# Log decays of a chunked selective scan: one f16 product of split running sums in place of two f16 products of masked steps

**Profiler page.** One profiled execution on the slowest core, in us unless ns is written; L12 is line 12 of the kernel. 1 busy time (PEld: TensorE's weight loads), 2 busy tenths in 40 slices (PEclk: granted clock), 3 DMA queues, 4 the chain that ended last, 5 costly groups with the idle time before them and its releaser, 6 DMA issues.

```text
span 1354.7 us, 43954 instructions; the slowest of 8 cores (1342.4 to 1354.7 us)
## 1 busy us (share of the span) xinstructions
PE 1217.7 (90%) x19080; PEld 867.2 (64%) x19080; DVE 791.6 (58%) x1360; ACT 655.9 (48%) x1526; POOL 409.6 (30%) x661
## 2 busy tenths in 40 slices
PE   4799999978989969889999999999799898788897
PEld 4677873445556845557897788534565586455587
DVE  3422247957764368985573123598487525799654
ACT  3344314456664447664434442245476545567451
POOL 5000000006655216665200000000176540477640
PEclk9799999988999979899979999999699999799999
DMA  6000000001000010004010000000100000100001
GB/s 111 1 1 1 1 1 1 0 1 27 4 4 2 3 25 4 4 15 60 3 48 1 1 1 1 0 1 0 26 4 4 3 3 2 26 4 4 3 3 47
DMA packets 33309, 15.24 MB, mean 11 GB/s; under 512 B 32288, under 2 KB 32864, under 8 KB 32992
## 3 DMA queue, kind: packets, MB, share of 16 engines
q1 hardware_dynamic: 31920, 12.14, 4.6%
q10 hardware_dynamic: 1200, 0.30, 0.1%
HBM read 6.10 MB, written 3.15 MB: 7 GB/s over the span
## 4 chain that ended last, share of the span: by engine, by line
PE 76%; DVE 12%; issue 5%; ACT 3%; SPq 2%; DVEq 1%; DMA 0%; ACTq 0%; POOL 0%; PEldq 0%
PE bank L977 9%; PE bank L709 7%; PE bank L697 7%; PE bank L920 6%; PE bank L885 6%; PE bank L864 5%; PE bank L906 5%; PE bank L960 5%; PE bank L757 4%; DVE arena L1477 4%; PE bank L786 3%; PE bank L999 2%; PE bank L719 2%; PE bank L545 2%; PE bank L727 2%
## 5 line engine op out<-in xcount | busy, mean ns | idle before, releaser
L1303 POOL TENSOR_TENSOR arena<-arena 128x96 f32<-128x96 f32 x256 | 125.5, 509 | 379.5 <-DVEq L349 379.5
L388 POOL TENSOR_TENSOR arena<-arena 128x384 f32<-128x384 f32 x128 | 147.0, 1149 | 115.8 <-ACT arena L1206 103.5
L1590 DVE TENSOR_TENSOR r<-a,tri 128x768 f16<-128x768 f16 x256 | 162.9, 638 | 2.8 <-PE bank L885 2.7
L1303 POOL TENSOR_TENSOR arena<-ecum,arena 128x96 f32<-128x96 f32 x256 | 118.7, 495 | 107.4 <-PE bank L960 91.8
L885 PE MATMUL bank<-r,after 128*128 128x384 f16 x512 | 134.2, 346 | 13.1 <-DVE arena L388 12.3
L1122 ACT ACTIVATE arena<-arena 96x256 f32<-96x256 f32 x256 | 136.9, 536 | 14.7 <-DVEq L349 14.7
L1074 ACT ACTIVATE arena<-bank,bias 128x384 f32<-128x384 f32 x144 | 83.7, 581 | 108.9 <-PE bank L697 105.6
L1639 DVE TENSOR_TENSOR arena<-arena,bank 96x512 f32<-96x512 f32 x64 | 63.9, 998 | 121.7 <-PE bank L977 121.5
L1456 DVE COPY arena<-bank 96x384 f32<-96x384 f32 x48 | 39.3, 818 | 158.5 <-PE bank L709 158.5
L1477 DVE SCALAR_TENSOR_TENSOR arena<-arena,wconv 96x1024 f32<-96x1024 f32 x88 | 112.2, 1280 | 24.7 <-ACT arena L1100 22.2
L977 PE MATMUL bank<-arena 32*32 32x128 f32 x3072 | 125.3, 271 | 0.0
(11 more groups left out here) (166 smaller groups left out, 1944.5 us busy)
## 6 DMA issues: line engine op xcount, KB each, us to landing
arena<-dec SPq DMA_DIRECT2D x4, 780.0 KB, 7.1
arena<-in_x SPq DMA_DIRECT2D x2, 1536.0 KB, 12.2
out<-arena SPq DMA_DIRECT2D x8, 384.0 KB, 3.0
arena<-in_x SPq DMA_DIRECT2D x2, 768.0 KB, 16.5
cst<-in_consts SPq DMA_DIRECT2D x1, 483.0 KB, 4.8
wbc<-in_wbc SPq DMA_DIRECT2D x1, 192.0 KB, 3.2
arena<-in_W2T ACTq DMA_DIRECT2D x1, 144.0 KB, 4.8
arena<-in_W ACTq DMA_DIRECT2D x1, 144.0 KB, 6.6
```

Of the source, the lines that this page charges most:

```text
L388: return eng.tensor_tensor(mk[:, c % WRING].rearrange("p (r t) -> p r t", r=R), decays, gm3[:, c, :].unsqueeze(1).broadcast_to((128, R, Q) ...
L1303: return tt(own_rows(c), rc(weight)[:, c, :].rearrange("p (g r) -> p g r", g=HALF).unsqueeze(3).broadcast_to((128, HALF, RH, N)), tok3[:, ...
L1590: v.tensor_tensor(r16[:, c % 2].rearrange("p k (t r) -> p k t r", r=R), a16[:, :, R * c:R * c + R].unsqueeze(2).broadcast_to((128, 2, Q, R ...
```

**Timings so far.**

| | before |
|---|---|
| median of 3 runs (lowest to highest), us | 1357.97 (1352.52 to 1368.01) |
| the profiled execution's own time, us | 1356.52 |
| its span on the slowest core, us | 1354.7 |
| spans of the eight cores, us | 1342.4 to 1354.7 |
| granted TensorE clock of the cores, share of full speed | 0.943 to 0.952 |
| PE / DVE / ACT / POOL busy | 90% / 58% / 48% / 30% |
| chain that ended last | PE 76%, DVE 12%, issue 5%, ACT 3% |
| L1590 VectorE, a over the mask, x256 | 162.9 us busy, mean 638 ns |
| L885 TensorE, log decays, x512 | 134.2 us busy, mean 346 ns |
| L388 GpSimd / VectorE, decays times G, x128 each | 147.0 / 69.6 us busy, mean 1149 / 544 ns |
| L1616 VectorE, inner part added to y (o = 1), x32 | 41.8 us busy, mean 1306 ns |
| L1122 ScalarE, u copied twice, x256 | 136.9 us busy, mean 536 ns |
| L1511 VectorE, mask on G, 128x512, x32 | 21.7 us busy, mean 688 ns |

**Reference program.**

```python
dt = jax.nn.softplus(dts + dtb)
decay = jnp.exp(dt * As)                      # As = -exp(A_logs), per direction and head
xu = dt[..., None] * us
def step(h, inp):
    dec, xu_t, b_t, c_t = inp
    h = dec[:, :, None, None] * h + xu_t[..., None] * b_t[:, :, None, :]
    y = jnp.einsum('bkdn,bkn->bkd', h, c_t)
    return (h, y)
```

**Modification.** The sum from s to t is written as a difference of running sums, P(t) - P(s). TensorE makes the running sums of eight chunks (a piece) in four copies on 24 partitions for each direction; ScalarE rounds them to f16 (`cums_in_half`) and VectorE keeps minus the f16 part, or minus the remainder, per row (`minus_parts`, all into `v16`). From `v16` VectorE lays out the two f16 operands of a piece, eight `tensor_scalar` operations of 128x512 (`lay_parts`): six for the right side, one per head, and two for the left side. Further rows of `v16` hold the step mask, scaled by 30000, so that pairs outside the triangle get a large negative sum. One f16 product of a chunk then gives all log decays. The operands of pieces 0 and 1 are laid before the loop, of pieces 2 to 7 inside it (`next_parts`, two operations in each of four of every eight chunks). a is clipped at -88 in eight parts, with four copies.

In the order o = 0 VectorE makes the product with G for all 64 chunks and GpSimd for none; in o = 1 they share as before. VectorE takes over the copies of u of every second chunk in o = 0 and of every fourth in o = 1 from ScalarE. Log decays now lie with the step innermost, (r t) where it was (t r). The other sums (`after`, `upto`, the heads') are kept, with other banks; `sums` moves behind the last products of G and begins with four 512-column products that fill four banks. `row_masks` sets up the factors once.

```diff
 VARCOL = 384
-SHARE = (2, 2)
+SHARE = (NC + 1, 2)
+UCOPY = (2, 4)
+PIECE = 8
+NPIECE = NC // PIECE
+KS = 4
+VR = KS * R
+CUMBANK = 4
+FLOOR = -88.0
+NEVER = 30000.0
 WARM1, WARM0, WARM2 = 2, 5, 8
 LN_EXP = "natural_log_exp_and_others"
 NEXTBC = 4
-EARLY, SUMS = 4, 6
...
-        after16 = sb("after16", 128, F16)
-        tri16 = sb("tri16", Q * R, F16)
+        steps16 = sb("steps16", Q, F16)
...
-        a16 = sb("a16", 2 * NC * R, F16)[:, :].rearrange("p (k n) -> p k n", k=2)
-        r16 = sb("r16", 2 * 2 * Q * R, F16)[:, :].rearrange("p (s k n) -> p s k n", s=2, k=2)
+        v16 = sb("v16", L, F16)
         rstds = sb("rstds", 4 * NBLK)[:, :].rearrange("p (i n) -> p i n", i=4)
...
-        dtraw, expn, onep, den, aclip = (take(NC * R, ring_at + k * NC * R) for k in range(5))
+        dtraw, expn, onep, den = (take(NC * R, ring_at + k * NC * R) for k in range(4))
+        aclip = take(NC * VR, ring_at)
+        h16 = take(PIECE * Q).bitcast(F16).rearrange("p (s n) -> p s n", s=2)
+        rhs16 = bct_flat[:, 0:PIECE * R * Q].bitcast(F16).rearrange("p (s i r t) -> p s i r t", s=2, i=PIECE, r=R)
+        lhs16 = bct_flat[:, PIECE * R * Q:].bitcast(F16).rearrange("p (s i d t) -> p s i d t", s=2, i=PIECE, d=2)
...
@@ -381,12 +405,24 @@
             if c >= ring:
                 eng.wait_ge(s, first + (c - (ring - 1)))
+        def u_on_dve(o, c):
+            return c % UCOPY[o] == 1
         def on_pool(o, c):
             return c % SHARE[o] == SHARE[o] - 1
         def weigh_g(eng, c, decays):
             return eng.tensor_tensor(mk[:, c % WRING].rearrange("p (r t) -> p r t", r=R), decays,
                                      gm3[:, c, :].unsqueeze(1).broadcast_to((128, R, Q)), ALU.mult)
+        def u_copied(eng, img, o, c):
+            dve_all = [NC // UCOPY[k] for k in range(2)]
+            n = (c - 1) // UCOPY[o] + 1
+            if u_on_dve(o, c):
+                eng.wait_ge(uc_dve, img * sum(dve_all) + sum(dve_all[:o]) + n)
...
+            def steps():
+                for d in range(2):
+                    mm(bank[0][64 + 32 * d:96 + 32 * d, 256:256 + Q], K["ident"][0:Q, 0:Q:2], K["tri"][0:Q, :],
+                           start=True, stop=True, skip_group_check=True)
...
@@ -814,14 +857,36 @@
                     def sums():
+                        pe.wait_ge(tok_out, img * (2 * NC // TB) + (o + 1) * (NC // TB))
+                        apart(pe)
+                        for k in range(CUMBANK):
+                            mm(bank[k][0:64, :], K["ident"][64:128, 0:64], cst[64:128, 0:512], start=True, stop=True, skip_group_check=True)
                         pe.wait_ge(aa_ready, img * 2 + (o + 1))
-                        mm(bank[7][:, 0:NC * R], K["after"], aa[:, :], start=True, stop=True).then_inc(cum_ready, 1)
-                        mm(bank[6][:, 0:NC * R], K["upto"], aa[:, :], start=True, stop=True)
-                        for h in range(R):
-                            for d in range(2):
-                                part = slice(Q * d, Q * d + Q)
-                                i = mm(bank[2 + d][0:C, 0:NC], headrow[part, h, :], rc(aa)[part, :, h], start=(h == 0), stop=(h == R - 1))
-                        i.then_inc(cum_ready, 1)
+                        apart(pe)
+                        mm(bank[7][:, 0:NC * R], K["after"], aa[:, :], start=True, stop=True, skip_group_check=True).then_inc(cum_ready, 1)
+                        for k in range(NPIECE):
+                            pe.wait_ge(clip_ready, (img * 2 + o) * NPIECE + (k + 1))
+                            if k >= CUMBANK:
+                                pe.wait_ge(v_ready, (img * 2 + o) * NPIECE + (k - CUMBANK + 1))
+                            apart(pe)
+                            for i in range(PIECE):
+                                c = PIECE * k + i
+                                for d in range(2):
+                                    j = mm(bank[k % CUMBANK][32 * d:32 * d + VR, i * Q:(i + 1) * Q], aclip[Q * d:Q * d + Q, c * VR:(c + 1) * VR],
+                                           K["tri"][Q * d:Q * d + Q, :], start=True, stop=True, skip_group_check=True)
+                            j.then_inc(cumt_ready, 1)
+                            if k == CUMBANK - 1:
+                                mm(bank[6][:, 0:NC * R], K["upto"], aa[:, :], start=True, stop=True, skip_group_check=True)
+                                pe.wait_ge(wsuf_ready, img * 2 + (o + 1))
+                                apart(pe)
+                                for h in range(R):
+                                    for d in range(2):
+                                        part = slice(Q * d, Q * d + Q)
...
                                 bc(o, b + 1)
                             tokens(b)
                         for b in range(EARLY, NC // CB):
-                            if b == SUMS:
-                                sums()
                             cb(o, b)
+                        sums()
...
@@ -874,16 +937,16 @@
                     def log_decay(c):
-                        pe.wait_ge(r_ready, n0 + (c + 1))
+                        k, i = divmod(c, PIECE)
+                        pe.wait_ge(parts_ready, (img * 2 + o) * NPIECE + (k + 1))
                         if c >= 2:
                             if on_pool(o, c - 2):
                                 pe.wait_ge(e_ready, n0 + (c - 1))
                             else:
                                 weighed(pe, img, o, c - 2)
-                        for k, part in enumerate((r16[:, c % 2, 0, :], r16[:, c % 2, 1, :])):
-                            i = mm(bank[2 + c % 2][:, 0:R * Q], after16[:, :], part, start=(k == 0), stop=(k == 1))
-                        i.then_inc(d_ready, 1)
+                        mm(bank[2 + c % 2][:, 0:R * Q], lhs16[:, k % 2, i].rearrange("p d s -> p (d s)"),
+                           rhs16[:, k % 2, i].rearrange("p r t -> p (r t)"), start=True, stop=True).then_inc(d_ready, 1)
...
-                    def copy_u_twice(c):
-                        reuse(act, ut_ready, n0, c, 4)
-                        ac(ud[0:C, c % 4], chunk(u4, o, c).unsqueeze(2).broadcast_to((C, HALF, 2, Q)),
-                           ACT.Copy).then_inc(uc_ready, 1)
+                    def copy_u(c):
+                        if not u_on_dve(o, c):
+                            reuse(act, ut_ready, n0, c, 4)
+                            ac(ud[0:C, c % 4], chunk(u4, o, c).unsqueeze(2).broadcast_to((C, HALF, 2, Q)), ACT.Copy).then_inc(uc_act, 1)
...
                         act.wait_ge(cum_ready, (img * 2 + o) * 2 + 1)
                         ac(wsuf[:, :], bank[7][:, 0:NC * R], ACT.Exp).then_inc(wsuf_ready, 1)
+                        for k in range(CUMBANK):
+                            cums_in_half(k)
                         act.wait_ge(cum_ready, (img * 2 + o) * 2 + 2)
-                        ac(dec[0:C, 1:SLOT], bank[2][0:C, 0:NC], ACT.Exp)
-                        ac(dec[0:C, SLOT:SLOT + NC], bank[3][0:C, 0:NC], ACT.Exp)
+                        ac(dec[0:C, 1:SLOT], bank[7][0:C, NC * R:NC * R + NC], ACT.Exp)
+                        ac(dec[0:C, SLOT:SLOT + NC], bank[6][0:C, NC * R:NC * R + NC], ACT.Exp)
                         ac(ecum[:, :], bank[6][:, 0:NC * R], ACT.Exp).then_inc(cum_exp, 1)
+                        for k in range(CUMBANK, NPIECE):
+                            cums_in_half(k)
+                    def cums_in_half(k):
+                        act.wait_ge(cumt_ready, (img * 2 + o) * NPIECE + (k + 1))
+                        if k >= 2:
+                            act.wait_ge(v_ready, (img * 2 + o) * NPIECE + (k - 1))
+                        ac(h16[0:64, k % 2], bank[k % CUMBANK][0:64, :], ACT.Copy).then_inc(h_ready, 1)
                     if o == 0:
...
@@ -1203,7 +1277,7 @@
                         if on_pool(o, c):
                             if c >= WRING:
                                 weighed(act, img, o, c - WRING)
-                            ac(ee[:, c % WRING, :].rearrange("p (r t) -> p r t", r=R), d.rearrange("p (t r) -> p r t", r=R), ACT.Exp).then_inc(e_ready, 1)
+                            ac(ee[:, c // 2 % 2, :], d, ACT.Exp).then_inc(e_ready, 1)
                         else:
...
                 dve.wait_ge(folded, 1)
+                own(v.tensor_copy(steps16[64:128, :], bank[0][64:128, 256:256 + Q]))
                 own(v.tensor_copy(lin[0:C, :], bank[0][0:C, 0:C]))
                 own(v.tensor_tensor(out0[0:C, :], bank[1][0:C, 0:1], b2[0:C, :], ALU.add))
...
+            def row_masks():
+                X = mybir.AxisListType.X
+                v.tensor_copy(v16[64:128, :].rearrange("p (c t) -> p c t", c=NC), steps16[64:128, :].unsqueeze(1).broadcast_to((64, NC, Q)))
+                own(v.tensor_tensor(kind.rearrange("p k r -> p (k r)"), K["ident"][:, 0:VR], K["ident"][:, 32:32 + VR], ALU.add))
+                v.tensor_reduce(kinds[:, :], kind, X, ALU.add)
+                for d in range(2):
```

(132 more changed lines are left out.)

**Effect.** Change in run time: +4.3%.

The changed kernel takes 1416.51 us (median of 4 runs, 1414.26 to 1425.68) against 1358.29 us: 1.0434 times the kernel before, 95% interval 1.0357 to 1.0511. It is slower by some 4%; the prediction was 1338 us, range 1314 to 1366.

The account below looks back on a forecast made before the run. TensorE was taken to pace the rows' loop, VectorE to bound the columns' loop too. Loops gain 42 us, first spreads 3 less masks, stages lose about 21: 1358 - 42 - 3 + 21 = 1334, called 1338 us, range 1314 to 1366.

Parts of the forecast that it names:

- the stage between a and the chunk loop: Before each chunk loop, 9.1 us from a to the loop: estimated 5 us more, four times, 20 us lost.
- a gain of 42 us in the chunk loops: Chunk loops: 64 x 0.14 + 64 x 0.19 = 21 us saved per image, 42 us for two.
- told as waits of VectorE: Stage before the loop: VectorE's operations stand in series, partly waiting for TensorE and ScalarE, within the 5 us more.
- VectorE's series: Stage before the loop: sixteen VectorE operations of about 0.3 us (clips, splits, laid pieces) in place of three.
- The strongest way to slower that was named: f16 layout operations take 0.7 us, VectorE bounds both loops, stages grow 10 us: 1378 us; slower by over 1%, chance 0.15.
- 0.17 was forecast: Chunk loops: TensorE loses one of two f16 products, 0.50 us falling to 0.33, so 0.17 us a chunk.
- TensorE still leads, at about 1.29 us: Rows' loop: VectorE stays near its old load and TensorE sets the pace, 1.43 us a chunk falling to about 1.29.
- the 1.35 us forecast for columns: Columns' loop: VectorE falls by some 0.3 us and the loop goes to about 1.35 us a chunk.
- The 1.54 us that the prediction took for columns before: Columns' loop before the change: 1.54 us a chunk, with VectorE hardly waiting and bounding it too.
- The masks set up once: Setting up the masks once was put at a cost of 1 or 2 us.

**Why the prediction was wrong.**

The change made the kernel 4.3% slower (1.0434, interval 1.0357 to 1.0511) where 1.5% faster was forecast.

**The main cause is the stage between a and the chunk loop.** It grew from 9 to 11 us to 24 to 26 us, four times, 58.8 us in sum, where the whole span of the median core grew by 57 us. The prediction did see that this stage would grow and that all engines await it, but put 5 us on it each time, 20 us in all; it grew by 14.7 us each time. These 39 us, and a gain of 42 us in the chunk loops that did not come, account for the 78 us between forecast and result. The terms of the stage that were mis-sized:

- *The products that fill four banks were not in the sum at all.* They stand behind the last products of G in TensorE's order, those ended at 303.2 us, and a was ready at 302.7 us: so all of the 7.0 us lay on the path. Each of the four took 1.75 us, at a granted clock of 0.50 for the 8 us from 304 to 312 us. With these products alone taken out, the ratio fell from 1.0434 to 1.0245, that is 26 us, and the stages shrank by 27.1 us in sum.
- *The running sums were told as waits of VectorE and had no term of their own.* TensorE makes them as 64 chunks times two directions of small f32 products, 5.0 us at mixed clock and 3.7 us at the full clock in the chain, 8.7 us a stage. An f32 product shows as two records in the trace; the 128 records of the second half take 29 ns each, the 256 of a stage 34 ns each. The Trainium skill ("TensorE: Matmul & The Clock Gate", "Wait — 56ns, not 53.3ns?") says that the start-to-start time of products never drops below about 25 ns however few columns they have; the trace's 29 ns lie above that, and no run here varies the columns.
- *VectorE's series was sized about rightly.* A layout operation takes 0.34 us back to back (six in 2.0 us) and 0.43 us by its own mean duration, where 0.30 to 0.40 was estimated. What of it shows at the end of the stage is the last split and the layout of piece 1, 3.3 us in rows. With piece 1 laid in the loop as well, the ratio went on from 1.0245 to 1.0164, 11 us, and the stages shrank by another 10.3 us. The strongest way to slower that was named, layout operations of 0.7 us, did not happen; the kernel became slower by another way.

So 37 of the 58.8 us are shown by taking work out of the stage. For the other 21.4 us, 5.3 us a stage, the running sums are the longest piece in the chain; no run took them out or shortened them, so their part is read from the chain and not shown by a run.

**The gain of 42 us in the loops did not come: 389.7 us before, 389.3 us after.** TensorE did lose 0.15 us a chunk in log products (134.2 to 96.3 us over 256 chunks; 0.17 was forecast), and they went from 23.8% to 9.2% of the chain in the rows' loop. The step that failed is "TensorE still leads, at about 1.29 us" a chunk in rows, and with it the 1.35 us forecast for columns. At the full clock, from chunk 8 to 60, a rows' chunk took 1.45 us before and after, a columns' chunk 1.48 us before and 1.44 us after; the two columns' loops also spent 54 us at the half clock after the change and 15 us before, and came out no shorter. The 1.54 us that the prediction took for columns before was read from 80 us of one core at a mean clock of 0.94, so some of that gain was never there to be had. Averages hid the order: a bank of log decays is free for the chunk after next only once its product with G is made. For odd chunks GpSimd read a copy and the bank was free after the exponent; now VectorE makes all products in rows, behind its copies, scalings and bursts of layout. TensorE's log product waits 22.6 us in all for VectorE's product. Giving GpSimd its half back took 7 us off the two rows' loops and put TensorE back on the chain; laying one operation a chunk took 12 us off all loops, part of it by the clock. Neither moved the whole kernel by more than its measurement is uncertain. With both, the filling products out and piece 1 laid in the loop, the kernel came to 1.0088: the loops 14.5 us shorter than before, the stages 21.4 us longer. So even then the saved product gave about a third of the 42 us forecast.

**The clock took a smaller part.** The loops spent 94.9 us at 1.2 GHz after the change and 34.1 us before; past the first chunks, a chunk takes 1.76 us there instead of 1.45. By these two paces, 61 us more at the half clock are worth an estimated 11 us of loop. The cores of the changed kernel's own run agree: where one of its four loops spent 1 us more at the half clock on a core than on the others, it took 0.18 us more (correlation 0.93 over the 32 loops). But spare products that kept TensorE busy up to the loop's start took 47 us of half clock away and only 2.6 us of loop: the first eight chunks of a rows' loop became 2.3 us faster, and the lead was lost by the loop's end. The ratio was 1.0491 [1.0412, 1.0569], no better. So the clock explains between 3 and 11 us of the 42, and by which way the lead was lost stays open.

**Smaller steps.** The masks set up once, put at 1 or 2 us, stand beside 3 us more ahead of the first a. The carried part after the loops became 5 us shorter in sum, which was not foreseen and is not explained here. What paces the columns' loop with the filling products out, piece 1 and all later layout in the loop at one operation a chunk, and GpSimd's share back (1.43 us a chunk at the full clock) stays open: in its chain VectorE, TensorE and GpSimd take turns.

**What to carry to other kernels.**

When work moves from a loop into the stage before it, cost each operation there on its engine's own order, from the moment the last input is ready, and look at what clock TensorE is granted in that stage; "it is idle there" is true only until the input comes. Fill or reset work behind the last product that has to wait lay wholly on the path here; whether it is free ahead of that product was not run. And when a loop's pace is put down to one engine, check that the ring between engines lets it run ahead: who frees a buffer is part of the cost of moving an operation.

**What the runs showed of the hardware.**

In the changed kernel TensorE was busy 4.00 of 4.00 us in both stretches from 304 to 312 us, first with filling products of a 64 x 64 part of the array and from 310.2 us with the first kept sum, and was still granted half its clock (core 6, here and below; stretch, length, TensorE busy, weight loads, VectorE, ScalarE, GpSimd busy, granted clock, DMA share, GB/s):

```profile
300.00:304.00 4.00, 3.61 (x62) 2.80 (x59) 3.90 (x13) 0.45 (x1) 0.00 (x0) 0.60 0.02 4
304.00:308.00 4.00, 4.00 (x6) 1.14 (x5) 0.82 (x3) 0.00 (x0) 0.00 (x0) 0.50 0.00 0
308.00:312.00 4.00, 4.00 (x11) 1.00 (x11) 0.00 (x0) 0.16 (x1) 0.00 (x0) 0.50 0.00 0
312.00:316.00 4.00, 4.00 (x108) 4.00 (x104) 1.69 (x3) 1.58 (x4) 0.00 (x0) 0.69 0.02 4
316.00:320.00 4.00, 4.00 (x86) 3.20 (x82) 3.69 (x9) 1.82 (x5) 0.00 (x0) 1.00 0.00 0
```

It rose to 1.00 with the running sums that came next. Without the filling products the running sums came at once, and the clock was back at 1.00 some 7 us earlier:

```profile
304.00:308.00 4.00, 4.00 (x83) 3.45 (x84) 1.52 (x4) 1.36 (x3) 0.00 (x0) 0.62 0.00 0
308.00:312.00 4.00, 4.00 (x88) 3.20 (x84) 3.73 (x8) 1.59 (x4) 0.00 (x0) 1.00 0.02 4
```

On all eight cores the half clock around the first a lasted 13.6 us with the filling products and 6.8 us without. The four spare products on the full array just before the loop, at 1.00 already, were followed by a loop that began at 1.00. In the chunk loops of the changed kernel the clock fell also in mid-loop, on some cores and not on others, with a chunk at 1.76 us instead of about 1.45.
